# 34 TensorE matmuls of a constant block at the head of a depool and mixture-of-experts kernel

**Trace summary.** The page is one execution under the profiler, slowest core; times in us unless marked ns, Lnnn a source line. Parts: engine busy times, 40 slices in busy tenths (PEclk is TensorE's granted clock), DMA queues, the critical chain, the costliest instruction groups (busy, mean ns, idle before and its releaser), DMA issues. The chain is left out here.

```text
span 769.3 us, 11683 instructions
## 1 busy us (share of the span) xinstructions
PE 702.6 (91%) x3812; PEld 608.3 (79%) x3813; DVE 465.3 (60%) x945; ACT 281.8 (37%) x585; POOL 376.5 (49%) x347
## 2 busy tenths in 40 slices
PE   2697997677899999999999999999999999999994
PEld 1355886676788998889789988988999789889883
DVE  7759698693446644557556447456574466465572
ACT  3633664132234332523434225235233334242260
POOL 5516055466541754137648440657465317566552
PEclk9589899588999999999999999999999999999998
DMA  7601322407212231132142220422422232221110
GB/s 247 243 1 55 110 87 103 128 5 249 69 58 75 93 117 62 29 143 97 62 149 90 81 65 3 164 95 53 163 95 77 36 122 82 76 36 43 55 34 26
DMA packets 38553, 68.80 MB, mean 89 GB/s; under 512 B 12685, under 2 KB 25876, under 8 KB 37500
## 3 DMA queue, kind: packets, MB, share of 16 engines
q1 hardware_dynamic: 25324, 40.34, 14.9%
q0 software_dynamic: 13200, 28.10, 12.6%
HBM read 53.13 MB, written 23.59 MB: 100 GB/s over the span
## 5 line engine op out<-in xcount | busy, mean ns | idle before, releaser
L822 ACT ACTIVATE sg<-ps 128x384 f32<-128x384 f32 (+3 forms) x160 | 83.7, 523 | 330.3 <-PE ps L1023 330.3
L641 POOL DMA_INDIRECT out_dram<-part,put x80 | 81.6, 1020 | 236.7 <-DVE part L1438 214.7
L1057 PE MATMUL ps<-w_use,act_h 128*128 128x512 f32 (+1 forms) x536 | 194.6, 403 | 2.4 <-DVE act_l L1405 1.6
L1417 DVE TENSOR_TENSOR hm<-sg,ps 128x384 f32<-128x384 f32 (+3 forms) x160 | 95.1, 595 | 161.3 <-ACT sg L822 159.0
L1059 PE MATMUL ps<-w_use,act_l 128*128 128x256 f32 (+1 forms) x536 | 151.6, 283 | 0.0
L1021 PE MATMUL ps<-xl_short,w_use 128*128 128x384 f32 (+2 forms) x384 | 127.4, 332 | 7.2 <-DVE hm L1417 3.2
L1022 PE MATMUL ps<-xh_short,w_use 128*128 128x384 f32 (+2 forms) x384 | 126.1, 328 | 0.0
L1023 PE MATMUL ps<-xh_short,w_use 128*128 128x384 f32 (+2 forms) x384 | 126.1, 328 | 0.0
L1057 PEld LDWEIGHTS ps<-w_use,act_h 128*128 128x128 f32 (+1 forms) x536 | 100.9, 188 | 28.6 <-issue 4.1
L1405 DVE TENSOR_TENSOR act_l<-hm,act_h 128x384 fp32r<-128x384 f32 (+3 forms) x160 | 121.0, 756 | 1.5
L1021 PE MATMUL ps<-xl_long,w_use 128*128 128x512 f32 x256 | 101.6, 397 | 2.6 <-PEq L1075 1.8
(11 more groups left out here) (211 smaller groups left out, 895.6 us busy)
## 6 DMA issues: line engine op xcount, KB each, us to landing
stage_up<-in_L_ffn_W_dram SPq DMA_DIRECT2D x34, 512.0 KB, 5.3
stage_down<-in_L_ffn_W_dram SPq DMA_DIRECT2D x14, 512.0 KB, 4.6
xs<-in_x_dram SPq DMA_DIRECT2D x4, 1024.0 KB, 11.0
out_dram<-xs SPq DMA_DIRECT2D x4, 1024.0 KB, 4.0
token_rows<-hn SPq DMA_DIRECT2D x4, 1024.0 KB, 6.8
rows<-token_rows,take POOLq DMA_INDIRECT x83, 2.8
part<-out_dram,put POOLq DMA_INDIRECT x80, 2.8
out_dram<-part,put POOLq DMA_INDIRECT x80, 2.4
```

The costliest lines, as they stand in the source:

```text
L641: pool.indirect_dma_start(out_rows, bass.IndirectOffsetOnAxis(ap=put[:, at_col:at_col + 1], axis=0), part[c][:, t, :], None, bounds_check= ...
L822: act.activation(sg[f % 2][:, 0:n], p_g[f % 2][:, 0:n], ACT.Silu).then_inc(sg_ready, 1)
L1057: pe.matmul(p_y[t % 2][0:m, :], act_h[:, f, ts], w2_use[:, f, :, :].rearrange("p h d -> p (h d)"), start=(f == 0), stop=False)
L1417: dve.tensor_tensor(hm[f % 2][:, 0:n], sg[f % 2][:, 0:n], p_u[f % 2][:, 0:n], ALU.mult)\
```

**Starting point.**

| | before |
|---|---|
| median of three runs, us | 774.66 |
| the profiled execution's own time, us | 771.03 |
| its span, us | 769.3 |
| mean granted TensorE clock | 0.954 |
| TensorE busy | 702.6 us (91%) |
| VectorE busy | 465.3 us (60%) |
| ScalarE busy | 281.8 us (37%) |
| GpSimd busy | 376.5 us (49%) |

**Computes.**

```python
x = x + xattn(layernorm(x), ctx, lens)       # the front
#   xattn: rmsnorm, @ W_in.T + b_in; plus a row of a decayed prefix scan of the normed
#   context, chosen for each token by the cumulative patch lengths
x = x + ffn(layernorm(x))                    # router, then eight experts
#   ffn: logits = x @ Wr; top 2 experts of each token; 1280 places an expert
h  = silu(xe @ W1) * (xe @ W3)               # xe: the rows of one expert
ye = h @ W2
out[token] += weight * ye                    # float32 throughout
```

**Patch.** A helper issues `n` matmuls of a block of bf16 ones by itself (512 columns each) into a bank of PSUM that later work overwrites. It is called with 14 ahead of the wait for the small inputs, and with 20 behind the products that spread the boundaries. Nothing reads the results, and no semaphore is raised by them.

```diff
             pe.matmul(p_cum[:, 1, :, :], upper[:, :], half_f[:, 1, :, :], start=False, stop=True).then_inc(cum_done, 1)
+
+            def keep_warm(n):
+
+                pe.wait_ge(consts_ready, 2)
+                for _ in range(n):
+                    pe.matmul(ps[:, 7, :], ones_b[:, :], ones_b[:, :].unsqueeze(1).to_broadcast([P, 4, P]),
+                              start=True, stop=True)
+
+            keep_warm(14)
             pe.wait_ge(small_in, SMALL)
             for k in range(KD):
                 for c in range(KD):
@@ -864,6 +873,7 @@
                                diag[:, h * n:(h + 1) * n, :, :].rearrange("p b a q -> p (b a q)"),
                                start=True, stop=True)
             mm.then_inc(bc_done, 1)
+            keep_warm(20)
 
             def count(b):
```

**Effect.** Run time went up by 1.6%.

| | before | after |
|---|---|---|
| median, us (four runs each) | 772.75 | 784.09 |
| lowest to highest, us | 769.15 to 777.17 | 780.79 to 786.61 |
| ratio to before, 95% interval | | 1.0155 (1.012 to 1.0189) |
| span of the profiled execution, us | 769.3 | 784.9 |
| instructions in the span | 11683 | 11751 |

The kernel became slower by 1.6%. The medians differ by 11.3 us and the two profiled spans by 15.6 us: the profiled execution of the change (786.61 us) is the slowest of its four, and what is read from the trace is that one execution's account.

What follows compares the result with a forecast made beforehand. TensorE's front was taken as bound by waits to 25.05 us, then by its 1.2 GHz clock. Filler fits the waits, 3 to 5 us idle lowers the clock again, gain nothing: 773 us, range 764 to 778.

Steps and rivals of the forecast that it cites:

- the 14 matmuls fit the first gap: In TensorE's 5.65 us wait for small inputs, 14 matmuls raise the clock; transposes and boundary products end near 16 us.
- 20 matmuls take about 4.4 us at full clock: In TensorE's wait for ScalarE's powers (17.08 to 25.05), they take 4.4 us, at most 6.4, leaving 3 to 5 idle.
- the clock falls again: After 3 to 5 us idle before 25.05, TensorE's clock is low again before the depool; 4.28 us idle had sufficed.
- the time stays: The front goes as before: about 773 us, no change beyond the scatter; within 1% had chance 0.75.
- the filler's price: In TensorE's two front gaps: the 14 matmuls cost next to nothing, the 20 take 4.4 us of waiting time.
- The one way to the other side: Second filler reaches near 25, clock holds, 25 to 43 us shrinks from 18 towards 9; 766 us; over 1% faster: 0.2.

**Why the prediction was wrong.**

The forecast was no change, 773 us (764 to 778), with one chance in twenty for slower by over 1%. The kernel became 1.6% slower, 784.09 us.

The main cause: the 34 matmuls and their weight loads are 68 instructions ahead of the expert loop, and they displace the loop's code. At the heads of the fifth and the seventh expert's pass the branch back to the loop's head took 7.03 and 7.04 us instead of 0.21, and TensorE stood still for 4.21 and 4.18 us, two packets of instructions landing in each wait; it came back at a mean granted clock of 0.69 and 0.71 over the next 10 us, with 41 or 42 matmuls instead of 61. The four passes around these waits grew by 13.8 us of the 15.6 by which the profiled spans differ. With the same filler in two short loops, which hold the code of 4 matmuls instead of 34, the kernel took 771.47 us beside 771.6, ratio 0.9983. With 68 semaphore increments in the filler's place and no matmul, the median was 786.92 us; with the increments behind the expert loop, 772.13.

- That the 14 matmuls fit the first gap, raise the clock ahead of the transposes and let the boundary products end near 16: right. They took 5.16 us, the four transposes 0.66 us instead of 1.12, and the products ended at about 15.7.
- That 20 matmuls take about 4.4 us at full clock, end near 20 and leave 3 to 5 us idle: right. They took 4.48 us, ended at 20.04 and left 5.04.
- That the clock falls again, so that the depool runs as before: right. The granted clock was 1.00 (2.4 GHz) up to 25.05 and 0.50 (1.2 GHz) for the 18 us behind it; in these 18 us the kernel before had 0.50 too, and as many matmuls, 39. The Trainium skill (TensorE: Matmul & The Clock Gate, Part 1) has the low clock as the default, which activity lifts and idleness brings back; this trace agrees, with 1.00 ahead of the 5.04 us of idle and 0.50 behind it.
- That therefore the time stays, "the front to go as before: about 773 us": this step failed. The forecast sums the filler's price as time of the array in idle gaps, and lets the rest of the kernel, 613 us of experts, follow from the front. The price of the instructions as code was no term of the sum; it measured 13.8 us of the 15.6 in the profiled execution.
- The one way to the other side that the prediction named, a clock that holds and 766 us, did not happen. It had no way by which the kernel becomes slower.

The page before held a hint. An instruction queue moved 15 packets of some 16 KB, and the trace has ten of them after the experts had begun: code was still being fetched while the loop ran. That trace also has two branches of TensorE inside the loop (L114, the choice by the number of tokens) that took 3.77 and 3.88 us, where most took about 0.1; the engine stood idle for 2.00 and 0.73 us behind them. That says that fetching code can cost time here and that place can matter, not that this displacement would hurt.

What stays open: why the two waits come behind the passes that took the branch for 320 columns and at no other turn, and why an execution with 68 increments showed one of them and not the other. One execution of each kernel was traced, so how the number of waits varies was not seen. The place of the loop is shown to be the cause: 68 increments ahead of the loop brought a wait and a slower kernel, the same 68 behind it did not (772.13 us), and with 256 instructions of increments ahead of it the expert part, from the first expert's matmul to the end, took 611.8 us, against 612.8 before and 626.9 in the change. Which code is dropped in which turn was not shown, nor what fills the 2 us or so of each wait that are left when the two packets have landed.

**What to carry to other kernels.**

Instructions that nobody waits for still take room in the engine's program: ahead of a long loop, compare the packets of the instruction queue and the "issue" waits at the loop's head before and after any edit, even one that only adds work in idle time. Filler in a short loop adds far less code; here it left no wait. As for the clock, this filler ended 5.04 us ahead of the work it was meant for, and nothing was left of it; no run here tried one that reaches up to the work.

**What the runs showed of the hardware that was not expected.**

- A branch back to the loop's head that met a fetch of code took 7.0 to 7.3 us instead of 0.21. It cost 4.2 to 4.5 us of standstill and then some 2.5 us more through the low clock (passes of 65.27 and 64.95 us instead of 62.63 and 62.54).
- The same displacement without filler gave 777.0 to 798.83 us over ten runs. That the number of such waits differs between executions of one program would explain it, and is not shown.
- Semaphore increments on TensorE are slow: 93 of them at the start, from 1.8 to 15.9 us, about 0.15 us each, held the first matmul back to 16.02 us, where it began at about 6.2 us before.
